# Three tables by native fp32 matmuls, small pieces between gathers, and tile 1's interaction in two passes

### What does this kernel compute?

```python
e = jnp.stack([tbl_0[ids[:, 0]], ..., tbl_25[ids[:, 25]]], axis=1)   # (2048, 26, 128)
combined = jnp.concatenate([e, r_dense_x[:, None, :]], axis=1)        # (2048, 27, 128)
interact = jnp.einsum('bfd,bgd->bfg', combined, combined)
z = interact[:, TRIU_I, TRIU_J]                                       # 351 pairs
h = jnp.concatenate([z, r_dense_x], axis=1)
h = jnp.maximum(h @ W_top1 + b_top1, 0.0)   # 479 -> 512
h = jnp.maximum(h @ W_top2 + b_top2, 0.0)   # 512 -> 256
y = h @ W_top3                              # 256 -> 1
```

### What does the change do?

- embT's features stand in the order dense, hot, cold, so that the last four are the last gathered group; the rows of z follow.
- GpSimd casts no high parts any more. Its zeroing of padding and its copies of the dense feature are cut into 28 small pieces, one behind each of the gathers 2 to 29, and the next gather waits for the piece.
- Tables 0, 1 and 2 are multiplied unsplit, as fp32. The other seven are split as before, all high parts on ScalarE, with three buffers each for high and low parts (four and three before).
- Tile 1 interacts twice: with features 1 to 22 first, then, behind the last transposes, with features 23 to 26 alone. The first layer of tile 1 is accumulated in two steps, its late products last, in two banks of two blocks each.
- The last ReLUs of tile 1 are shared by ScalarE and VectorE. Tile 0's second layer and output stand ahead of tile 1's first layer.

```diff
-ORDER = [NF] + COLD + HOT
+ORDER = [NF] + HOT + COLD
...
-HIGH_BY_POOL = {4: 12, 6: 16, 8: 20}
-HIGH_CHUNKS = 2
-AHEAD = 2
+NATIVE = [0, 1, 2]
+SPLIT = [3, 4, 5, 6, 7, 8, 9]
+NBUF = 3
+AHEAD = 3
...
-PAD_BEHIND = [{4: 0, 5: 1, 6: 2, 7: 3}, {25: 0, 26: 1, 27: 2, 28: 3}]
-DENSE_BEHIND = {8: (0, 0), 9: (0, 1), 10: (1, 0), 11: (1, 1)}
+PADS = [NF + 1, NF + 1 - PER_BANK]
+PAD_SIZE, DENSE_SIZE = 16, [32, 16]
+PIECES = ([("pad", 0, b) for b in range(0, P, PAD_SIZE)] + [("dense", 0, b) for b in range(0, P, DENSE_SIZE[0])]
+          + [("pad", 1, b) for b in range(0, P, PAD_SIZE)] + [("dense", 1, b) for b in range(0, P, DENSE_SIZE[1])])
+FIRST_PIECE = 2
...
+EARLY_STEPS, LATE_STEPS = range(NDIRECT - 1), range(NDIRECT - 1, NDIRECT)
...
+                if kind == "pad":
+                    samples = slice(P * s + b, P * s + b + PAD_SIZE)
+                    nc.gpsimd.memset(embT[:, samples, PADS[s]:PITCH], 0.0).then_inc(pad_zero, 1)
+                    pool.wait_ge(pad_zero, done)
+                else:
...
+                    nc.gpsimd.tensor_copy(embT[:, samples, 0].rearrange("d (i e) -> d e i", e=2),
+                                          source[:, :, i0:i0 + n]).then_inc(dense_put, 1)
+                    pool.wait_ge(dense_put, done)
-                for t, first in HIGH_BY_POOL.items():
...
-                        nc.gpsimd.tensor_copy(tab_hi[t % NSPLIT][:, chunks, :], raw_of(t)[:, chunks, :]
-                                              ).then_inc(high_by_pool[t], 1)
...
             for j in range(NPAIR_HOT):
                 make_hot(j)
                 for t in pair_tables(j):
-                    make_low(t)
+                    if t in SPLIT:
+                        make_low(t)
...
+                if FILLS[n][0] == "O" and t in NATIVE:
                     for c in range(NCH[t]):
+                        last = nc.tensor.matmul(bank[:, 0:BLK], raw_of(t)[:, c, :], hot_chunk(t, c).bitcast(F32),
+                                                start=(c == 0), stop=(c == NCH[t] - 1))
...
-                            embT[:, b:b + 2, :].rearrange("d e f -> d (e f)"), embT[:, b:b + 2, 1:NF + 1],
+                            embT[:, b:b + 2, :].rearrange("d e f -> d (e f)"), embT[:, b:b + 2, first:end],
...
+            pe.wait_ge(emptied, NEARLY + 1)
...
+            for part in range(NPART):
+                interact(1, part, 1, NF + 1 - PER_BANK, interacted[1])
+            pe.wait_ge(h1_ready[0], NH1)
+            for n in range(NH2):
+                second_layer(0, n)
+            pe.wait_ge(h2_ready[0], NH2)
+            output(0)
             fill(NEARLY + 1)
...
             pe.wait_ge(dots_by_vector[1], NPART)
             pe.wait_ge(dots_by_scalar[1], NPART)
-            first_layer(1, 0)
-            output(0)
-            for m in range(1, NH1):
-                first_layer(1, m)
-            second_layer(1)
+            first_layer(1, 0, EARLY_STEPS)
+            first_layer(1, 1, EARLY_STEPS)
+            pe.wait_ge(emptied, NEARLY + 2)
+            for part in range(NPART):
+                interact(1, part, NF + 1 - PER_BANK, NF + 1, interacted_late)
+            first_layer(1, 2, EARLY_STEPS)
+            first_layer(1, 3, EARLY_STEPS)
+            pe.wait_ge(late_by_vector, NPART)
+            pe.wait_ge(late_by_scalar, NPART)
+            for m in range(NH1):
+                first_layer_late(1, m)
+            pe.wait_ge(y_ready, 1)
+            pe.wait_ge(h1_ready[1], 2)
+            pe.wait_ge(h1_ready_vector, 2)
+            for n in range(NH2):
+                second_layer(1, n)
+            pe.wait_ge(h2_ready[1], 1)
+            pe.wait_ge(h2_ready_vector, 1)
             output(1)
```

More of the change, by code:

```diff
@@ L29 @@
 NCOLD = len(COLD)
-ORDER = [NF] + COLD + HOT
+ORDER = [NF] + HOT + COLD
 PITCH = 32
 NCH = [-(-ROWS[f] // P) for f in HOT]
-CH0 = [sum(NCH[:t]) for t in range(NHOT + 1)]
 LOADS = [[0], [1], [2, 3, 4], [5, 6, 7], [8, 9]]
 LOAD_OF = {t: n for n, ts in enumerate(LOADS) for t in ts}
+CH0 = [sum(NCH[:t]) for t in range(NHOT)]
+NCHUNK = sum(NCH)
 PAIR = 2
@@ L46 @@
 assert NHOT % PAIR == 0
-NSPLIT = 4
-NLOW = 3
-HIGH_BY_POOL = {4: 12, 6: 16, 8: 20}
-HIGH_CHUNKS = 2
-AHEAD = 2
-HIGH_BY_SCALAR = [t for t in range(NHOT) if t not in HIGH_BY_POOL]
-SPLIT_CH = max(NCH)
-NPLACE = 2
+NPLACE = 2
+NATIVE = [0, 1, 2]
+SPLIT = [3, 4, 5, 6, 7, 8, 9]
+assert sorted(NATIVE + SPLIT) == list(range(NHOT))
+NBUF = 3
+AHEAD = 3
+SPLIT_CH = max(NCH[t] for t in SPLIT)
 PER_BANK = 4
@@ L84, in direct_feature, with pieces_until @@
 def direct_feature(j, k):
-    return FIRST_DIRECT + NDIRECT * j + k
-PADS_OF_TILE = 4
-PAD_BEHIND = [{4: 0, 5: 1, 6: 2, 7: 3}, {25: 0, 26: 1, 27: 2, 28: 3}]
-DENSE_BEHIND = {8: (0, 0), 9: (0, 1), 10: (1, 0), 11: (1, 1)}
+    return FIRST_DIRECT + NQ * k + j
+PADS = [NF + 1, NF + 1 - PER_BANK]
[3 more added lines that the diff above has]
+FIRST_PIECE = 2
+def pieces_until(kind, s):
+    return sum(1 for k, tile, _ in PIECES if k == kind and tile <= s)
 EARLY = [("O", 0), ("O", 1), ("T", 0, 0), ("O", 2), ("T", 0, 1), ("O", 3), ("T", 0, 2), ("O", 4), ("O", 5),
@@ L201, in layer_bank @@
         def layer_bank(s, m):
-            return (hp[m % 2] if s == 0 else zp[m])[:, 0:P]
+            return hp[m % 2][:, 0:P] if s == 0 else hp[m // 2][:, P * (m % 2):P * (m % 2 + 1)]
         def second_bank(s, n):
-            return (tp, hp)[s][n][:, 0:P]
+            return (hp, tp)[s][n][:, 0:P]
         def out_bank(s):
@@ L253, in raw_of, with buffer_of, wait_buffer @@
         def raw_of(t):
[L254 to L260, removed]
+            return raw[:, CH0[t]:CH0[t] + NCH[t], :]
+        def buffer_of(t):
+            return SPLIT.index(t) % NBUF
+        def wait_buffer(engine, t):
+            if SPLIT.index(t) >= NBUF:
+                engine.wait_ge(filled, FILL_OF[SPLIT[SPLIT.index(t) - NBUF]] + 1)
         block = ctx.enter_context(nc.Block())
@@ L266, in load_tables @@
             def load_tables(n):
-                chunks = slice(CH0[LOADS[n][0]], CH0[LOADS[n][-1] + 1])
+                chunks = slice(CH0[LOADS[n][0]], CH0[LOADS[n][-1]] + NCH[LOADS[n][-1]])
                 sp.dma_start(raw[:, chunks, :], d["hot_tables"][:, chunks, :]).then_inc(tables_in[n], 16)
@@ L303, in behind_gather @@
-                for t, first in HIGH_BY_POOL.items():
[L304 to L311, removed]
-                        nc.gpsimd.tensor_copy(tab_hi[t % NSPLIT][:, chunks, :], raw_of(t)[:, chunks, :]
-                                              ).then_inc(high_by_pool[t], 1)
+                if not 0 <= i - FIRST_PIECE < len(PIECES):
+                    return
@@ new lines, in behind_gather @@
+                kind, s, b = PIECES[i - FIRST_PIECE]
+                done = sum(1 for k, _, _ in PIECES[:i - FIRST_PIECE + 1] if k == kind)
+                if kind == "pad":
[3 more added lines that the diff above has]
+                else:
+                    if done == 1:
+                        pool.wait_ge(early_in, 16)
+                    half, i0 = b // (P // 2), b % (P // 2) // 2
+                    n = DENSE_SIZE[s] // 2
+                    source = dense_t[:, P * s + P // 2 * half:P * s + P // 2 * (half + 1)].rearrange(
+                        "d (e i) -> d e i", e=2)
+                    samples = slice(P * s + b, P * s + b + DENSE_SIZE[s])
+                    nc.gpsimd.tensor_copy(embT[:, samples, 0].rearrange("d (i e) -> d e i", e=2),
+                                          source[:, :, i0:i0 + n]).then_inc(dense_put, 1)
+                    pool.wait_ge(dense_put, done)
@@ L322, in _, with place_rest @@
                     behind_gather(s * NCOLD + n)
-        def place(copy, s, part, quadrants, rest_done, direct_done):
+        def place_rest(copy, s, part, quadrants, done):
             for c in quadrants:
@@ L330, in place, with place_direct @@
                                                          ].rearrange("a i b -> a b i"))
-            last.then_inc(rest_done, 1)
+            last.then_inc(done, 1)
+        def place_direct(copy, s, part, quadrants, steps, done):
             for c in quadrants:
@@ L334, in place @@
                 for j in range(NQ):
[L335 to L339, removed]
+                    b = direct_feature(j, steps[0]) - 1
+                    last = copy(z[QUAD * j:QUAD * (j + 1), steps[0]:steps[-1] + 1, row:row + PART],
+                                dot_slots(PART * part, PART)[
+                                    QUAD * c:QUAD * (c + 1), :, c % 2, b:b + NQ * (len(steps) - 1) + 1:NQ
+                                ].rearrange("a i b -> a b i"))
+            last.then_inc(done, 1)
         @block.scalar
@@ L359, in empty, with place_dots, place_late, relu_first @@
                 if FILLS[n][0] == "O":
-                    nc.scalar.copy(embT[:, :, 1 + NCOLD + FILLS[n][1]], bank[:, 0:BLK]).then_inc(emptied, 1)
+                    nc.scalar.copy(embT[:, :, 1 + FILLS[n][1]], bank[:, 0:BLK]).then_inc(emptied, 1)
                 else:
```

(124 more changed lines are left out.)

93 lines of the change are left out of this document (44 added, 49 removed).

### Where does the old version spend its time?

One profiled execution on the slowest core, in us unless ns is written; L12 is line 12 of the kernel. 1 busy time (PEld: TensorE's weight loads), 2 busy tenths in 40 slices (PEclk: granted clock), 3 DMA queues, 4 the chain that ended last, 5 costly groups with the idle time before them and its releaser, 6 DMA issues.

```text
span 90.0 us, 1548 instructions; the slowest of 8 cores (86.8 to 90.0 us)
## 1 busy us (share of the span) xinstructions
PE 62.2 (69%) x606; PEld 57.9 (64%) x606; DVE 45.6 (51%) x110; ACT 38.5 (43%) x85; POOL 45.0 (50%) x61
## 2 busy tenths in 40 slices
PE   0036089993780399669725996960999999499971
PEld 0023089982770399578615996951999999379960
DVE  1057999627930899969999000398000029900000
ACT  3109901584424042556280022399114429932231
POOL 0048799899989998999898986000000000000000
PEclk9999999999955558999997599997557999999999
DMA  1989999999999962111111212101000000000000
GB/s 21 188 209 297 292 311 341 326 320 314 322 324 308 303 234 64 31 33 29 55 33 29 58 29 66 29 0 16 14 4 0 0 7 0 12 11 0 7 0 0
DMA packets 2462, 10.43 MB, mean 116 GB/s; under 512 B 803, under 2 KB 1132, under 8 KB 1942
## 3 DMA queue, kind: packets, MB, share of 16 engines
q1 hardware_dynamic: 1374, 8.07, 29.8%
q0 software_dynamic: 1024, 2.10, 8.9%
q10 hardware_dynamic: 56, 0.15, 0.6%
HBM read 10.21 MB, written 0.00 MB: 114 GB/s over the span
## 4 chain that ended last, share of the span: by engine, by line
PE 38%; DVE 18%; POOL 15%; DMA 14%; issue 8%; ACT 3%; DVEq 0%
POOL emb L318 13%; DMA emb<-tbl,ids_ok 10%; DVE z L336 7%; PE hp L525 6%; PE hp L491 6%; DVE hot L441 6%; PE hp L493 5%; PE dots L512 5%; DMA ids_lim<-ids_cold 4%; PE dots L525 4%; DVE emb L328 3%; PE hp L535 2%; PE hp L523 2%; PE dots L523 2%; PE hp L528 1%
## 5 line engine op out<-in xcount | busy, mean ns | idle before, releaser
L318 POOL DMA_INDIRECT emb<-tbl,ids_ok x32 | 33.7, 1053 | 10.4 <-DVE ids_ok L427 5.1
L441 DVE TENSOR_SCALAR hot<-behind 128x512 fp32r<-128x512 f16 (+1 forms) x44 | 20.5, 537 | 1.4 <-ACT behind L347 1.4
L452 DVE TENSOR_TENSOR tab_lo<-raw,tab_hi 128x512 fp32r<-128x512 f32 (+1 forms) x20 | 14.7, 784 | 7.8 <-POOL tab_hi L312 4.0
L491 PE MATMUL hp<-hot,tab_hi 128*128 128x256 f32 x44 | 13.7, 338 | 3.7 <-issue 3.6
L491 PE MATMUL tp<-hot,tab_hi 128*128 128x256 f32 x42 | 13.7, 348 | 3.5 <-DVE tab_lo L452 3.3
L493 PE MATMUL tp<-hot,tab_lo 128*128 128x256 f32 x42 | 13.4, 341 | 0.0
L491 PEld LDWEIGHTS hp<-hot,tab_hi 128*128 128x128 f32 x44 | 10.6, 241 | 4.3 <-issue 4.3
L491 PEld LDWEIGHTS tp<-hot,tab_hi 128*128 128x128 f32 x42 | 10.5, 251 | 4.1 <-issue 4.1
L493 PE MATMUL hp<-hot,tab_lo 128*128 128x256 f32 x44 | 13.1, 325 | 0.0
L328 DVE COPY emb<-dots 10x160 f32<-10x160 f32 x8 | 2.5, 314 | 19.1 <-PE dots L512 19.0
L493 PEld LDWEIGHTS tp<-hot,tab_lo 128*128 128x128 f32 x42 | 10.6, 252 | 0.0
(11 more groups left out here) (50 smaller groups left out, 75.0 us busy)
## 6 DMA issues: line engine op xcount, KB each, us to landing
weights_sb<-weights SPq DMA_DIRECT2D x1, 2052.0 KB, 28.5
raw<-hot_tables SPq DMA_DIRECT2D x1, 1664.0 KB, 19.5
raw<-hot_tables SPq DMA_DIRECT2D x1, 1536.0 KB, 13.4
raw<-hot_tables SPq DMA_DIRECT2D x1, 1280.0 KB, 24.2
raw<-hot_tables SPq DMA_DIRECT2D x2, 512.0 KB, 7.2
emb<-tbl,ids_ok POOLq DMA_INDIRECT x32, 5.2
early_sb<-early SPq DMA_DIRECT2D x1, 192.0 KB, 7.6
hot_load_sb<-hot_load ACTq DMA_DIRECT2D x1, 147.3 KB
```

The costliest lines, as they stand in the source:

```text
L318: nc.gpsimd.indirect_dma_start(emb[s][:, n, :], None, cold_tables[n], bass.IndirectOffsetOnAxis(ids_ok[:, s, n:n + 1], 0),).then_inc(gathe ...
L441: last = nc.vector.tensor_scalar(hot[j % NPLACE][:, BLK * at:BLK * (at + len(ts))].rearrange("p (t b) -> p t b", b=BLK), behind[:, ts[0]:t ...
L452: last = nc.vector.tensor_tensor(tab_lo[t % NLOW][:, c, :], raw_of(t)[:, c, :], tab_hi[t % NSPLIT][:, c, :].bitcast(F32), ALU.subtract)
L491: nc.tensor.matmul(bank[:, 0:BLK], tab_hi[t % NSPLIT][:, c, :], hot_chunk(t, c), start=(c == 0), stop=False)
```

### How long did it take before?

| | |
|---|---|
| time, median of 3 runs | 91.22 us (91.04 to 93.32) |
| the profiled execution's own time | 91.77 us |
| its span, slowest core (5) | 90.0 us (cores 86.8 to 90.0) |
| TensorE busy | 62.2 us (69%), 606 matmuls |
| VectorE busy | 45.6 us (51%) |
| ScalarE busy | 38.5 us (43%) |
| GpSimd busy | 45.0 us (50%) |
| mean granted TensorE clock, core 5 | 0.886 |

### What was predicted before the run?

Up to 55 us a loop of VectorE's masks and low parts, TensorE's multiplies and returning buffers was taken as the bound. 91.2 less 6.5 gained in the first half plus 5.0 lost at the end gave 89.7 us, range 86.5 to 93.5.

### Did it help?

New time over old: 1.0915, so slower.

The changed kernel takes 100.09 us (median of 4 runs, 98.67 to 100.73) against 91.13 us; the ratio is 1.0915, with a 95% interval of 1.068 to 1.115. The forecast was 89.7 us. The profiled execution took 98.67 us, its slowest core (1) spans 96.9 us.

A forecast was written before the change was run, and what follows sets the result against it.

The forecast's parts named there:

- loss at the end: Tile 1's split interaction and new order: claimed to buy nothing and give back 5.0 us in all.
- late pass: Tile 1's second interaction: reloads all weights for few columns, estimated 1.7 us a part, 3.4 us for two.
- work put ahead: Second ReLUs, tile 0's output and last transposes ahead of tile 1's first layer: about 1.5 us more.
- bunched ReLUs: Tile 1's first-layer ReLUs come in a bunch at that layer's end: 0.6 us more.
- shorter copies: Earlier copies, ahead of tile 1's first layer, shrink: 0.5 us less.
- gain of the first half: Up to the last early fill: 6.5 us credited of 8.4, since buffers wait for TensorE's fills too.
- 4.4 us of subtractions: VectorE in the first half: three of ten tables leave its subtraction, 14.7 us busy in all, saving 4.4 us.
- 4.0 us of waiting for GpSimd's casts: VectorE in the first half: its 4.0 us of waiting for those casts falls away.
- the gathers end earlier: GpSimd's gathers: end earlier with its casts gone and only small pieces left; no size given.
- strongest way to slower: Native tables at half clock cost 20 us, eat the first half's gain; longer tail makes 95 us; slower overall 0.20.

### Why was the prediction wrong?

The main cause of the measured 100.09 us is the new second half of the change: tile 1's interaction in two passes and the order of work that goes with it. With that half put back to one pass in the old order and the rest of the change kept, the kernel took 90.55 us (0.988 of before); with that half alone on the kernel before, 101.61 us (1.118). The prediction had the right sign for each half and both sizes wrong, the gain too large and the loss too small.

**The loss at the end was forecast as 5.0 us and is 9.5** (100.09 less 90.55). Its three terms, from kernels that lead from the old second half to the new one in steps. The step to the late pass also puts the last transposes back behind tile 0's output. The medians contain stalls of cores 0 to 3; the fourth column, the end of TensorE's last product on cores 4 to 7 in the profiled execution, does not:

| kernel | time, us | step | cores 4 to 7, us | step | forecast |
|---|---|---|---|---|---|
| first half of the change, old second half | 90.55 | | 83.72 | | |
| one pass, new order | 94.21 | +3.7 | 86.65 | +2.93 | +1.6 (work put ahead 1.5, bunched ReLUs 0.6, shorter copies -0.5) |
| late pass over all 52 columns | 97.83 | +3.6 | 89.86 | +3.21 | +3.4 |
| late pass over 8 columns, the change | 100.09 | +2.3 | 92.61 | +2.75 | none |

- The late pass, tile 1's second interaction with the last four features, was sized rightly: its 128 matmuls, each with its weight load, set its time, not its columns. At full clock it takes 3.9 us with 8 columns to a product, and 3.94 with 52. The page "TensorE: Matmul & The Clock Gate" of the Trainium skill, section "LDWEIGHTS (loading the stationary operand)", says that a load's time goes by the columns of the weights. The traces fit that, since passes over the same 64-column weights took 3.9 us with 8, 44 and 52 moving columns, but no run varied the columns of the weights or took the loads away, so that the loads are the bound is not shown.
- The order was mis-sized, by 1.3 us on cores 4 to 7 and by 2.1 in the medians. The forecast saw the second ReLUs, the output and the last transposes in front of tile 1's first layer. It did not see what moved further ahead, in tile 0's first layer: the other late transposes left a stretch in which TensorE stood anyway and came to lie between the blocks of that layer, and the product with those dots that reach z by a DMA, moved from last to second, waits 0.2 to 0.6 us for that transfer. It did not see the clock there either: with one pass in the new order the stretch from tile 0's first layer to tile 1's interaction took 9.5 us on the mean of eight cores against 7.5 in the old order, and TensorE was at half clock for 5.7 us of it against 3.2. At half pace 2.5 us more cost some 1.3 us, an estimate that makes the clock the larger part of these 2.0 us.
- The clock at the end has no term in the forecast's sum. On six of eight cores of the changed kernel the granted clock went from 1.0 to 0.5 (1.2 GHz) in the late pass or right behind it, and up to 6.7 us ran at half pace. Before it fell, TensorE had run through the short products of the late pass without a gap: busy 5.00 of 5.00 us in the stage in which it fell. With 52 columns in each product, the same number of them and the same weights, it stayed at 1.0 on all cores, and the kernel was 2.3 us faster. The Trainium skill, same page, section "HAM oscillation — how this bites in real kernels", ties the half clock to waits in which TensorE stands; here it fell in a stage without such waits, and the measurement decides.

**The gain of the first half was forecast as 6.5 us and is about 1.** The forecast took 4.4 us of subtractions and 4.0 us of waiting for GpSimd's casts off VectorE and credited 6.5. The subtractions went (14.7 to 9.9 us busy), but they were not what ended last: with all ten tables split again, in the same kernel with the old second half, the last early fill came at 52.4 us against 51.9 and the time at 91.59 us against 90.55, no difference that these runs resolve. The step that failed is "the gathers end earlier". They end at 55 us in both kernels, because GpSimd's 13 casts (0.54 us each on average) went, but its 12 larger pieces became 28 small ones (0.30 us each on average) with a wait behind each: a gather came every 1.6 us on average before, and comes every 1.6 us after. And TensorE waits for them: it stands until the second gathered group of tile 1 has landed, 0.7 to 4.5 us after the change, and starts on it at 44.2 us on average against 45.3 before; the last two tables come behind it. With GpSimd's waits removed, four cores had their gathers some 4 us earlier, and their last early fill with them (47.5 us against 51.5): there the gathers set the pace. What was gained did not reach every core: with the old second half TensorE's last product ended 3.1 us earlier than before on cores 4 to 7 and 0.5 us on cores 0 to 3, and the slowest core sets the time.

**Of the 3.2 us by which tile 0's interaction started earlier, most was lost at once.** On four cores it stalled beside the last gathers (8.1 us on core 0 in place of 3.9). The slowest core of before, the one that the forecast read, showed no such stall; core 2 of before did (7.55 us). The moved transposes, the wait for the transfer and the clock took more; tile 1's interaction began only 0.5 us earlier.

**The strongest way to slower was the wrong one.** It had the three tables that are multiplied unsplit run at half clock, 20 us in all, and outlast the third gather's landing. The third of them ran at full clock (eight 256-column chunks in 3.62 us, 0.45 each, as estimated), the first two took 9.6 us together (7.2 at that rate), and TensorE still stood 3.75 us before that landing at 29.8 us. They cost nothing and gained nothing that these runs resolve.

What is not settled: why the engines of one die's cores stall beside the gathers. No row names what is waited for. Without GpSimd's waits the stalls grew, but the four cores of the other die ran the same gathers, at nearly the same pace, without them, and no run separated the pace from the wait itself. With all tables split again the stalls fell on cores 4 to 7 in place of 0 to 3. Nor is it settled what about the short products let the clock fall.

### What carries over to other kernels?

A pass that is split in two pays for all its matmuls and weight loads twice, however few columns the second half has; it is worth that only if the operand that it defers is what the first half would wait for, and here the last gathers were issued by 56 us, while the old order transposes them at 65 to 68 us without waiting. Before crediting time taken off a busy engine, look for the idle time in front of its instructions: 7.8 us became 14.6, and that is where the saving went. When an order is changed, go through what ran in the gaps of the old one, since a piece moved out of a gap costs its full length, and read the clock behind the gap: here 2.5 us more at half clock cost more than the piece.

### What did the runs show of the hardware?

- The granted clock fell to half in and behind a pass in which TensorE had no idle time: 128 matmuls of 8 columns, clock 1.0 to 0.5. The same 128 matmuls with 52 columns kept 1.0.
- While GpSimd issues gathers one after another, the other engines of a core can be held up. Without the wait behind the small pieces (a gather every 1.38 to 1.44 us on the four cores of one die, 1.45 to 1.46 on those of the other, 1.6 with the wait) the first four finished 24 to 74 matmuls in 16 us where the others finished 140 to 216, at nearly the same 44 to 47 GB/s, and the kernel took 114.17 us in place of 100.09. A wait on GpSimd's own piece of 0.3 us on average was worth 14 us there. What holds the engines up is open.
- An fp32 matmul of 256 columns costs 0.45 us at full clock, against 0.24 for the two rounded ones that replace it.
